# Conv, attention and expert layers in one program: downs of the experts in three runs, a shorter attention stage, tail by token tile

## What was changed

- The downs of pairs 0 and 1 run after the last step of their pair, six groups each; those of pairs 2 and 3 after all ups, five each, followed by the shared ones. `gated` becomes a function over 22 slots: 16 in `rings` and 6 in `cr`, also memory of the scans.
- The gate operations stand in one piece (`gates`) after step 10, and ScalarE's exponential of the router goes from step 7 to step 10. `gate_pair` goes to steps 25 and 29, and its sum to step 37.
- Attention: 7 fillers ahead of the turning of `tn` and none behind it; the turning by transposes; v in two halves, tiles 0 and 1 in bank 4 copied by VectorE, tiles 2 and 3 in bank 7 copied by ScalarE.
- Tail: the sum by tile of 128 tokens, TensorE waits tile by tile, and the second half of the output is issued by ScalarE.

```diff
-GATED = 4 * BODY
+GATED = 2 * STEPS
+GATE_AT = [2 * STEPS + 3, 2 * STEPS + 7]
+ADD_AT = 3 * STEPS + 4
...
+        def gated(S):
+            slot = S % GATED
+            return ringed[:, slot] if slot < 4 * BODY else cr[:, slot - 4 * BODY]
...
+            act.wait_ge(v_ready, 2)
+            nc.scalar.activation(v[:, 2:4, 0:C], ps[:, 7, 0:2 * C].rearrange("p (t c) -> p t c", t=2), ACT.Copy).then_inc(v_kept_a, 1)
             act.wait_ge(prT_ready, NT)
...
-                    if S == 7:
+                    if S == STEPS - 1:
                         nc.scalar.preload_act_table_set("exp_and_others")
                         act.wait_ge(lsub_ready, 1)
...
+            act.wait_ge(half_ready, 2)
+            act.dma_start(out[:, 2:4, :], res[:, 2:4, :]).then_inc(stored, 16)
...
-            nc.vector.tensor_copy(v[:, :, 0:C], ps[:, 4, 0:NT * C].rearrange("p (t c) -> p t c", t=NT)).then_inc(v_kept, 1)
+            nc.vector.tensor_copy(v[:, 0:2, 0:C], ps[:, 4, 0:2 * C].rearrange("p (t c) -> p t c", t=2)).then_inc(v_kept_d, 1)
...
                     if S == 2:
                         router_max()
-                    gate_step(S)
-                    if pair == PAIRS - FOLDED and s in (2, 5):
-                        gate_pair(s // 3)
+                    if S == STEPS - 1:
+                        gates()
+                    if S in GATE_AT:
+                        gate_pair(GATE_AT.index(S))
+                    if S == ADD_AT:
+                        dve.wait_ge(y_gated, 2)
+                        nc.vector.tensor_tensor(pre, pre, late, ALU.add).then_inc(y_gated, 1)
...
-            for b in range(B):
-                one = slice(b * L, (b + 1) * L)
+            for t in range(NT):
+                one = slice(t * P, (t + 1) * P)
                 nc.vector.tensor_tensor(ysb[:, one], ps[:, BANK_O, one], pre[:, one], ALU.add).then_inc(y_piece, 1)
...
-            keep_warm(8)
+            keep_warm(7)
             for t in range(NT):
                 pe.wait_ge(tn_ready, t // 2 + 1)
-                last = nc.tensor.matmul(ps[0:C, 1 + 2 * (t // 2), (t % 2) * P:(t % 2 + 1) * P], tn[:, t, :], ident[:],
-                                        start=True, stop=True)
+                last = nc.tensor.transpose(ps[0:C, 1 + 2 * (t // 2), (t % 2) * P:(t % 2 + 1) * P], tn[:, t, :], ident[:])
                 if t % 2:
                     last.then_inc(tnT_ready, 1)
-            keep_warm(1)
...
-                last = nc.tensor.matmul(ps[:, 4, t * C:(t + 1) * C], tnT[:, t * P:(t + 1) * P], wqkv[:, 2, :], start=True, stop=True)
-            last.then_inc(v_ready, 1)
+                last = nc.tensor.matmul(ps[:, (4, 7)[t // 2], (t % 2) * C:(t % 2 + 1) * C], tnT[:, t * P:(t + 1) * P], wqkv[:, 2, :],
+                                        start=True, stop=True)
+                if t % 2:
+                    last.then_inc(v_ready, 1)
...
-                    if pair and s == 1:
-                        for j in range(GROUPS // 2, GROUPS - int(pair > PAIRS - FOLDED)):
-                            downs(pair - 1, j)
...
-                    if s == 7:
-                        for j in range(GROUPS // 2):
-                            downs(pair, j)
-            for j in range(GROUPS // 2, GROUPS - 1):
-                downs(PAIRS - 1, j)
+                if pair < PAIRS - FOLDED:
+                    for j in range(GROUPS):
+                        downs(pair, j)
+            for pair in range(PAIRS - FOLDED, PAIRS):
+                for j in range(GROUPS - 1):
+                    downs(pair, j)
             shared_downs()
...
-                pe.wait_ge(y_piece, b + 1)
                 for t in (2 * b, 2 * b + 1):
+                    pe.wait_ge(y_piece, t + 1)
```

More of the change, by code:

```diff
@@ L125, in hybrid_kernel @@
         hs, cs, hc = (rings[:, r].rearrange("p (q t) -> p q t", q=BODY) for r in (1, 2, 3))
-        gated = rings[:].rearrange("p r (q t) -> p (r q) t", q=BODY)
+        ringed = rings[:].rearrange("p r (q t) -> p (r q) t", q=BODY)
         b_tok = sb("b_tok", [P, NT, 2, 2 * N])
@@ L401, in _ @@
                     sp.dma_start(*gate_row(gmap[part, f], 2 * pair + e)).then_inc(map_in[f], 16)
[L402 to L404 removed]
+            sp.wait_ge(half_ready, 1)
+            sp.dma_start(out[:, 0:2, :], res[:, 0:2, :]).then_inc(stored, 16)
             sp.wait_ge(stored, 16 * B)
@@ L863, in softmax @@
                 chain(nc.vector.tensor_tensor(pb[:], le[:], over(g3[:], E), ALU.mult))
[L865 to L887, removed]
-                    chain(nc.vector.tensor_tensor(pb[:], pb[:], over(g3[:], E), ALU.mult))
-                    nc.vector.tensor_tensor(gate[:], oh1[:], pb[:], ALU.mult).then_inc(gate_ready, 1)
-                    dve.wait_ge(gate_ready, 1)
@@ new lines, in gates @@
+            def gates():
+                softmax()
+                chain(nc.vector.tensor_reduce(m1[:], pb[:], AX.X, ALU.max))
+                chain(nc.vector.tensor_tensor(key[:], pb[:], over(m1[:], E), ALU.is_equal))
+                chain(nc.vector.tensor_tensor(key[:], key[:], ranks, ALU.mult))
+                chain(nc.vector.tensor_reduce(g1[:], key[:], AX.X, ALU.max))
+                chain(nc.vector.tensor_tensor(oh1[:], key[:], over(g1[:], E), ALU.is_equal))
+                chain(nc.vector.scalar_tensor_tensor(pb2[:], oh1[:], -4.0, pb[:], ALU.mult, ALU.add))
+                chain(nc.vector.tensor_reduce(m2[:], pb2[:], AX.X, ALU.max))
+                chain(nc.vector.tensor_tensor(key[:], pb2[:], over(m2[:], E), ALU.is_equal))
+                chain(nc.vector.tensor_tensor(key[:], key[:], ranks, ALU.mult))
+                chain(nc.vector.tensor_reduce(g1[:], key[:], AX.X, ALU.max))
+                chain(nc.vector.tensor_tensor(oh2[:], key[:], over(g1[:], E), ALU.is_equal))
+                chain(nc.vector.tensor_tensor(oh1[:], oh1[:], oh2[:], ALU.add))
+                chain(nc.vector.tensor_tensor(g2[:], m1[:], m2[:], ALU.add))
+                chain(nc.vector.tensor_scalar(g2[:], g2[:], 1e-9, None, ALU.add))
+                chain(nc.vector.reciprocal(g3[:], g2[:]))
+                chain(nc.vector.tensor_tensor(pb[:], pb[:], over(g3[:], E), ALU.mult))
+                nc.vector.tensor_tensor(gate[:], oh1[:], pb[:], ALU.mult).then_inc(gate_ready, 1)
+                dve.wait_ge(gate_ready, 1)
@@ L895, in gate_pair @@
                 nc.vector.tensor_tensor(late if pair else pre, ps[:, BANK_O + pair, :], gq[:, pair], ALU.mult).then_inc(y_gated, 1)
-                if pair:
-                    dve.wait_ge(y_gated, 2)
-                    nc.vector.tensor_tensor(pre, pre, late, ALU.add).then_inc(y_gated, 1)
             nc.vector.tensor_tensor(stack[:], ident[:, 0:C], ident[:, C:2 * C], ALU.add).then_inc(stack_set, 1)
@@ L1258, in downs @@
                     last = nc.tensor.matmul(ps[e * C:(e + 1) * C, bank, :], wdn[0:rows, pair, tile, :],
-                                            gated[0:rows, (STEPS * pair + s) % GATED, :], start=first,
+                                            gated(STEPS * pair + s)[0:rows], start=first,
                                             stop=j == GROUPS - 1)
@@ L1268, in shared_downs @@
                     last = nc.tensor.matmul(ps[f * C:(f + 1) * C, BANK_O, :], wdn[:, pair, SHARED, :],
-                                            gated[:, (STEPS * pair + STEPS - 1) % GATED, :], start=False, stop=True)
+                                            gated(STEPS * pair + STEPS - 1), start=False, stop=True)
                 last.then_inc(down_done, 1)
```

11 lines of the change are left out of this document (6 added, 5 removed).

## The program it belongs to

```python
x = x + _L0_conv_ref(_gn(x), ...)              # conv 3x3, four scans of 16 states
t = _to_tokens(x)
t = t + _L1_attn_ref(_ln_t(t), ...)            # each token looks at 3 neighbours on either side
t = t + _L1_ffn_ref(_ln_t(t), ...)             # 8 experts of 682 hidden units, 2 of them per token

def _L1_attn_ref(x, Wq, bq, Wk, bk, Wv, bv):
    Q, K, V = x @ Wq.T + bq, x @ Wk.T + bk, x @ Wv.T + bv
    scores = einsum('bnd,bnwd->bnw', Q, K[:, idx]) / sqrt(D)     # w: the 7 offsets, masked at the ends
    return einsum('bnw,bnwd->bnd', softmax(scores), V[:, idx])

def _L1_ffn_ref(x, router_w, w1, w2, w3):
    probs = softmax(flat @ router_w.T)
    topk_probs, topk_idx = top_k(probs, 2)
    gates = onehot(topk_idx) * topk_probs / sum(topk_probs)
    h = silu(einsum('nc,ehc->neh', flat, w1)) * einsum('nc,ehc->neh', flat, w3)
    return einsum('ne,nec->nc', gates, einsum('neh,ech->nec', h, w2))
```

## Baseline

| | |
|---|---|
| median of 3 runs | 198.12 us (197.68 to 200.74) |
| the profiled execution | 197.53 us |
| its span, first to last instruction | 195.7 us |
| PE busy | 187.6 us (96%), 772 records |
| DVE busy | 150.9 us (77%) |
| ACT busy | 134.3 us (69%) |
| POOL busy | 97.9 us (50%) |
| attention stage | about 113 to 129 us of the span |
| feed-forward stage | about 129 to 191.6 us |

### Profiler output for the unedited kernel

How to read it: one execution, slowest core, us unless ns; L and a number is a source line. 1 busy time by engine, 2 the same in 40 slices (tenths; PEclk the granted TensorE clock), 3 DMA queues, 4 the chain that set the end, 5 groups by cost and what they waited for, 6 DMA issues and landing times.

```text
span 195.7 us, 2729 instructions
## 1 busy us (share of the span) xinstructions
PE 187.6 (96%) x772; PEld 86.7 (44%) x772; DVE 150.9 (77%) x251; ACT 134.3 (69%) x297; POOL 97.9 (50%) x100
## 2 busy tenths in 40 slices
PE   7799999899999998999999999989999999999993
PEld 2334644364546543545455257654323333233331
DVE  6586899989999999999999864856595463855552
ACT  3629897999999999999999424456844263354330
POOL 6516667798999999999999700000000315000000
PEclk9999999999999999999999999999999999999999
DMA  4699372577767797899776992000000551000000
GB/s 137 156 234 183 120 247 102 179 231 244 248 216 249 290 281 227 266 287 286 278 269 194 221 181 32 0 0 0 0 5 3 135 131 43 15 3 0 0 0 27
DMA packets 23452, 28.00 MB, mean 143 GB/s; under 512 B 8153, under 2 KB 12734, under 8 KB 23438
## 3 DMA queue, kind: packets, MB, share of 16 engines
q1 hardware_dynamic: 23262, 27.73, 49.5%
q10 hardware_dynamic: 176, 0.10, 0.2%
HBM read 27.38 MB, written 0.44 MB: 142 GB/s over the span
## 4 chain that ended last, share of the span: by engine, by line
PE 39%; POOL 11%; DVE 4%; issue 4%; DMA 3%; POOLq 0%; DVEq 0%
PE ps L1238 21%; POOL rings L468 11%; PE ps L1258 10%; DMA cr<-bc_rows 3%; PE ps L939 1%; DVE rings L747 1%; PE ps L1014 1%; PE ps L1188 1%; PE ps L1268 1%; PE ps L1207 1%; PE ps L1296 1%; PE ps L1159 1%; PE ps L1170 1%; DVE t L841 0%; PE ps L1163 0%
## 5 line engine op out<-in xcount | busy, mean ns | idle before, releaser
L468 POOL TENSOR_TENSOR rings<-rings,cr 128x512 f32<-128x512 f32 x59 | 73.4, 1278 | 6.6 <-DVE rings L747 5.0
L747 DVE TENSOR_TENSOR_SCAN rings<-rings,ps 128x512 f32<-128x512 f32 x64 | 73.7, 1201 | 0.6
L635 ACT ACTIVATE si<-ps 128x512 f32<-128x512 f32 (+1 forms) x44 | 26.3, 597 | 31.2 <-PE ps L1238 30.8
L916 DVE TENSOR_TENSOR rings<-ps,si 128x512 f32<-128x512 f32 (+1 forms) x42 | 28.8, 690 | 23.8 <-ACT si L635 23.3
L560 ACT ACTIVATE rings<-delta,a_neg 128x510 f32<-128x510 f32 x64 | 46.6, 780 | 0.7 <-DVE rings L747 0.6
L1238 PE MATMUL ps<-fd,wup 64*128 64x512 f32 (+1 forms) x136 | 41.3, 606 | 0.6 <-DVE fd L849 0.5
L541 ACT ACTIVATE scaled<-ps,b_tok 128x128 f32<-128x128 f32 x124 | 37.1, 440 | 0.0
L1014 PE MATMUL ps<-rings,ident 128*128 128x512 f32 x64 | 32.4, 599 | 1.0 <-POOL rings L468 0.7
L1014 PE MATMUL ps<-rings,flip 128*128 128x512 f32 x64 | 31.9, 601 | 0.5 <-POOL rings L468 0.2
L490 POOL TENSOR_TENSOR fdg<-fd,gb 64x512 f32<-64x512 f32 x4 | 5.0, 1268 | 49.7 <-DMA gb<-g_rows 49.7
L1238 PEld LDWEIGHTS ps<-fd,wup 64*128 64x128 f32 (+1 forms) x136 | 15.7, 182 | 23.7 <-issue 12.4
(11 more groups left out here) (215 smaller groups left out, 174.3 us busy)
## 6 DMA issues: line engine op xcount, KB each, us to landing
cr<-bc_rows SPq DMA_DIRECT2D x48, 256.0 KB, 4.2
br<-bc_rows SPq DMA_DIRECT2D x17, 256.0 KB, 4.3
cr<-c_rows SPq DMA_DIRECT2D x12, 256.0 KB, 3.5
wup<-w_up_dram SPq DMA_DIRECT2D x8, 341.0 KB, 6.2
wdn<-w_down_dram SPq DMA_DIRECT2D x4, 160.0 KB
wdn<-w_down_dram SPq DMA_DIRECT2D x4, 128.0 KB
gb<-g_rows SPq DMA_DIRECT2D x4, 128.0 KB, 4.8
delta<-g_rows SPq DMA_DIRECT2D x4, 128.0 KB, 3.9
```

What stands on the lines that cost most here:

```text
L468: nc.gpsimd.tensor_tensor(hc[:, q], hs[:, q], cr[:, row_slot(n)] if n >= ROWS_FROM else cs[:, q], ALU.mult).then_inc(weighted, 1)
L635: nc.scalar.activation(si[0:rows, S % 2, :], ps[0:rows, BANK_H + 2 * (S % 3), :], ACT.Silu).then_inc(silu_ready, 1)
L747: nc.vector.tensor_tensor_scan(hs[:, q, :], da[:, q].rearrange("p b l -> p (b l)"), driven(q), 0.0, ALU.mult, ALU.add).then_inc(scanned, 1)
L916: nc.vector.tensor_tensor(gated[0:rows, S % GATED, :], linear, si[0:rows, S % 2, :], ALU.mult).then_inc(glu_ready, 1)
```

## Forecast, written ahead of the run

TensorE bounds the feed-forward part, chains of handovers the attention stage and tail. Feed-forward -1.25, attention -0.63 and tail -0.1 sum to -2.0 us: 197.53 to 195.5, plus 0.3 for the runs' median, 195.8 us; range 194.0 to 198.2.

## Timing with the edit

The edit saved 1.1% of the run time.

| | median us | runs | lowest, highest |
|---|---|---|---|
| before | 198.68 | 20 | 197.23, 202.11 |
| after | 196.9 | 20 | 195.04, 201.01 |

The ratio of the times is 0.9888, with a 95% interval of 0.9863 to 0.9912: 1.1% faster, no change by the bound of 2%. The forecast was 195.8 us, in a range of 194.0 to 198.2. The profiled execution took 196.59 us, with a span of 194.8 (before: 197.53 and 195.7).

The account below looks back on a forecast made before the run.

Parts of the forecast that it names:

- Downs in three runs: Feed-forward part: 3 excursions from ups to downs and back instead of 8, 0.34 us each, saving 1.7 us.
- first rival: Feed-forward part: the fixed 0.34 us follows waits on products, not the tile change; +1.7, 197.5 us; chance 0.10.
- Gate work: Feed-forward part: gate operations in one piece after step 10 lie under 12 pairs of downs and stop delaying ups, -0.2 us.
- The cover: Downs after step 10 hide the gate operations: gates ready at 7.3 us, TensorE asks at 8.5, margin 1.2 us.
- Stalls, +0.8 us: Last two pairs' 22 steps: extra VectorE operations at steps 25, 29, 32 and 37 cost 1.1 us in place of 0.3.
- second rival: Feed-forward part: VectorE paces the long stretches, every third of 44 steps slipping; +1.0, 196.8 us; chance 0.10.
- third rival: Long stretch of ups: VectorE's extra operations are absorbed, so the +0.8 us falls away; 195.0 us; chance 0.13.
- End of the downs: End of the feed-forward part: shared downs no longer wait for the last product, roughly -0.15 us.
- Attention: Attention stage: one filler fewer ahead -0.23, transposes -0.21, no filler behind -0.09, v copy split about -0.1; sum -0.63 us.
- Tail: Kernel's end: sum by tile lets TensorE start 0.15 us earlier, ScalarE's output queue saves nothing; -0.1 us in all.
- The clock: Attention stage: TensorE at 1.2 GHz until the feed-forward part, some +7 us, 203 us; chance 0.06.
- clock below 1.00 after 117 us: From the attention stage on: a granted clock under 1.00 was one sign that would show the forecast wrong.

Follow-up runs that it names:

- the experiment: Kernel after with before's attention stage and tail, against the same with the new tail: shared downs' end to last `res` 1.77 against 1.64 us; span 194.2 to 194.5 against 194.1.

## Looking back

### Why the prediction was right, and where not

**Downs in three runs, -1.7 us.** Right, and the price of an excursion is shown: five put back cost 5 x 0.35 us. The first rival (switching gives nothing back) has fallen. That it is the change of tiling, and not new weights, is argued from the rows: the shared downs, with other weights but the same tiling, follow the downs with 0.88 us for two pairs, 0.02 more than the pairs themselves. The Trainium skill, page "TensorEngine Tiling (Array Packing)", section "Key Properties", has the drain at a change of mode; the runs agree and give it a size: 0.15 us into the downs, 0.20 into the ups.

**Gate work, -0.2 us.** Right: the transpose of the gates (148.41) follows its ups at once, and the ups of steps 11 to 13 take 2.77 us for 6 pairs, 2.58 + 0.19. The cover held.

**Stalls, +0.8 us.** Right, and in its parts too. I had 3 x 0.31 + 0.2 = 1.1 us in the long stretch; it was 20.24 - 19.11 = 1.13, at the four steps named: 0.31 at 29, 0.37 at 33, 0.14 at 35 and 0.32 at 41. The terms do not stand each for itself: taking the two gated pairs and the sum away gave 0.72, not 0.93 to 1.0, since the `mixed` product, 0.14 behind a stall two steps earlier, then costs 0.41 alone. What they are set against was a little more than I had: before, 0.31 and two slips of 0.07 (the stretches of 4.56 us at 155.68 and 171.36), so the change is 1.13 - 0.45 = +0.68. VectorE pacing the stretch (second rival) did not happen: 9.67 us for 22 pairs is 0.43 each where no extra operation stands; and the extras were not absorbed (third rival).

**End of the downs, -0.15 us.** The shared downs take 0.88 us instead of 1.10 (timeline of before, 190.53), -0.22. The feed-forward part as a whole gave -1.53 us by the rows against the -1.25 forecast: 5 x 0.35 = -1.75 for the excursions, -0.23 for the gate work, +0.68 for the stalls and -0.22 here make -1.52. Its kernel alone has spans of 194.2 to 194.5 against 195.7 to 196.0, about -1.5 too.

**Attention, -0.63 us.** Right without the fall: 10.55 instead of 11.13, -0.58. The terms were not quite additive. The first leg gained 0.47, not 0.23 + 0.21 + 0.09 = 0.53. The 0.09 for the filler behind the turning was a wrong reading: the product starts 0.56 us after the copy does, with that filler or without. The transposes alone gave 0.35, not 0.21. The first copy of `tnT` starts 117.69 - 116.90 = 0.79 us after the first `tn`, as said (0.8). The later part gained 0.11 by the split of v, as said (0.1): from the product with `w_qk` to `fd` it is 128.17 - 118.97 = 9.20 us in the kernel before with fewer fillers and the split, and 132.21 - 122.91 = 9.30 in the one with transposes and without it.

**Tail, -0.1 us.** Right: -0.12 in the table, -0.13 in the experiment. ScalarE's issue took 0.35 us, not up to 0.2 dearer.

**The clock.** This is the step that failed, and the forecast's own sign of it (clock below 1.00 after 117 us) came. I gave the fall 0.06 and a price of +7 us, as a case of its own that would turn the result. A mean clock under 0.995 came in 8 of 20 executions, the profiled one among them, and there the price was 1.4 us. The error was to take the fall as lasting until the feed-forward part: it lay in the window from 121 to 125 us alone, 3.4 us at the lower level, on two blocks of matmuls, while 7.3 us of work would have to run there for twice its time to cost +7. One execution of after, at 0.971 and 5.7 us longer, comes near the case as I had it. A small and frequent fall was missing among the cases, and it makes up the distance between 195.8 and the median of 196.9: the twelve executions without a fall have a median span of 193.5, the profiled one 194.8, and with 1.4 off its time would be 195.2. That the ratio of 0.9888 is so near the 1.2% forecast is in part luck: 0.3 us more was gained than forecast, and the fall took as much or more back. The Trainium skill, page "TensorE: Matmul & The Clock Gate", section "Part 4: PE-mode transpose", says that transposes do not bring the full clock. The runs agree only in part: with transposes the clock fell in 23 of 67 executions, with matmuls in 7 of 114, and yet with all its fillers the kernel with transposes ran 10 of 12 executions at the full clock.

The balance: forecast -2.0 us, undisturbed -2.3 us (-1.5 feed-forward, -0.6 attention, -0.1 tail, the rest between executions), and the fall gives 1.5 us or more of it back in two executions of five.

### What to carry to other kernels

Put matmuls of one tiling together: each change there and back cost 0.35 us beside its work, but look at which other engine's result the long downs had been hiding (here GpSimd's tokens, VectorE's gated pairs) and move those operations under a block that stays. Before taking fillers or passes away from a stage of short handovers, look at the clock over many executions, not at one profile: a fall may come in only a part of them. A time saved on a chain and a clock lost on it can have the same cause.

### What the runs showed of the hardware

- The same program had a mean granted clock of 0.998 or more in 12 executions of 20 and of 0.971 to 0.991 in 8. In the profiled one, at 0.991, granted clock 0.57 from 121 to 125 us, the level of 1.2 GHz took a block of eight transposes from 0.88 to 1.71 us.
- The fall began after, not during, the emptier stretch: 117.6 to 121 us still has 1.00 with TensorE busy 2.94 of 3.40 us, and it is the fully busy window behind it that has 0.57.
- Fillers of 0.2 us put where TensorE waits anyway cost nothing (1.35 us for the first leg with and without); two of them behind the `w_qk` product cost some 0.1 us of the stage (10.64 against 10.55 us).
